# Query projection of a latent-attention layer: one tile at a time, or stages of neighbouring tiles interleaved

### Which function is being tuned?

```python
xn = _layernorm(x)
# attention, the part in question
q_a = _rmsnorm(xn @ w_q_a, q_a_ln_w)                 # 2048 -> 1536
q = (q_a @ w_q_b).reshape(b, s, H, DN + DR)          # 16 heads, 128 + 64
q_nope, q_pe = (q[..., :DN], q[..., DN:])
q_pe = q_pe * cos + _rotate_half(q_pe) * sin
...
# absorbed attention over the sequence (causal softmax), then
y = jnp.einsum('bqhr,hre->bqe', o_ckv, w_o_abs)
# and a gated feed-forward of the same xn
h = jax.nn.silu(gate) * up
out = x + y + jnp.einsum('bsi,hi->bsh', h, w_down)
```

### What was edited?

The loop body is cut into functions, one per step of a tile, and the new loop emits steps of up to three tiles in one turn: the first projection and the norm of tile `it`, the transposes of the rotated queries of tile `it - 2`, and the transposes, spill, second projection and rotation of tile `it - 1`. The normed tile `qa_bf` gets a second buffer. The instructions within a step and the PSUM banks are the same as before; the waits between steps are adapted to the new order.

```diff
-            qa_bf = psb("qa_bf", [128, QLR], BF16)
+            qa_bf = [psb(f"qa_bf{i}", [128, QLR], BF16) for i in range(2)]
...
+            def stage_norm(i):
+                b.waits("scalar", [(T, t_qa_t[i]),
+                                   (V, v3_t[i - 1]) if i > 0 else None])
...
+                b.waits("vector", [(Sc, s4_t[i]),
+                                   (T, t_tqa[i - 2]) if i >= 2 else None])
+                v3_t[i] = b.op("vector", lambda e, i=i: e.tensor_tensor(
+                    qa_bf[i % 2][:, :], qa_f[:, :], lnq_rep[:, :], ALU.mult), V)
+
+            def stage_tqa(i):
+                sl = i % 2
+                b.waits("tensor", [(V, v3_t[i]), pt_free[0], pt_free[1],
+                                   qat_free[sl]])
...
+            def stage_rope(i):
+                b.waits("vector", [(T, t_pe_t[i]),
+                                   (T, t_tqpe[i - 1]) if i >= 1 else None])
...
+            def stage_tqpe(i):
+                nonlocal qpeT_ready
+                b.waits("tensor", [(V, rope_v[i]), pt_free[0]])
...
+            stage_load(0)
+            for it in range(NT + 2):
+                if it < NT:
+                    stage_qa(it)
+                    stage_load(it + 1)
+                    stage_norm(it)
+                if it >= 2 and it - 2 < NT:
+                    stage_tqpe(it - 2)
+                if it >= 1 and it - 1 < NT:
+                    stage_tqa(it - 1)
+                    stage_spill(it - 1)
+                    stage_qpe(it - 1)
+                    stage_rope(it - 1)
```

More of the change, by code:

```diff
@@ L418, in build_nc, with stage_load, stage_qa @@
             qpeT_ready = 0
[L420 to L425, removed]
+            d_xn_t = [None] * (NT + 1)
+            t_qa_t = [None] * NT
+            s4_t = [None] * NT
+            v3_t = [None] * NT
+            v4_t = [None] * NT
+            t_pe_t = [None] * NT
+            rope_v = [None] * NT
+            t_tqa = [None] * NT
+            t_tqpe = [None] * NT
+            def stage_load(i):
+                if i >= NT:
+                    return
+                b.waits("sync", [xnt_free2[i % 2], xnt_dma[i]])
+                d_xn_t[i] = SQ.dma((lambda i: _dma3(
+                    xnt_t[i % 2], xnt_scr[:, :, i * 128:(i + 1) * 128], 128))(i))
+            def stage_qa(i):
+                sl = i % 2
+                b.waits("tensor", [d_wqa, d_xn_t[i],
                                    ps_free[0], ps_free[1], ps_free[2]])
@@ L433, in build_nc @@
                             T if ec == 15 else None)
-                t_qa = b.cnt[T]
-                xnt_free2[sl] = (T, t_qa)
-                b.wait("scalar", T, t_qa)
+                t_qa_t[i] = b.cnt[T]
+                xnt_free2[sl] = (T, t_qa_t[i])
+            def stage_norm(i):
+                b.waits("scalar", [(T, t_qa_t[i]),
+                                   (V, v3_t[i - 1]) if i > 0 else None])
                 for lg in range(3):
@@ L456, in build_nc @@
                         scale=invq[:, :]), Sc if lg == 2 else None)
-                s4 = b.cnt[Sc]
+                s4_t[i] = b.cnt[Sc]
                 for lg in range(3):
[L459 to L463, removed]
+                    ps_free[lg] = (Sc, s4_t[i])
+                b.waits("vector", [(Sc, s4_t[i]),
[3 more added lines that the diff above has]
+            def stage_tqa(i):
+                sl = i % 2
+                b.waits("tensor", [(V, v3_t[i]), pt_free[0], pt_free[1],
+                                   qat_free[sl]])
                 for lc in range(12):
                     pb = lc // 8
-                    b.op("tensor", lambda e, lc=lc, pb=pb: e.matmul(
+                    b.op("tensor", lambda e, lc=lc, pb=pb, i=i: e.matmul(
                         PT[pb][:, (lc % 8) * 128:((lc % 8) + 1) * 128],
-                        qa_bf[:, lc * 128:(lc + 1) * 128], ident[:, :],
+                        qa_bf[i % 2][:, lc * 128:(lc + 1) * 128], ident[:, :],
                         is_transpose=True, start=(lc % 8 == 0),
@@ L471, in build_nc, with stage_spill, stage_qpe @@
                         T if lc in (7, 11) else None)
-                t_tr = b.cnt[T]
-                b.wait("vector", T, t_tr)
+                t_tqa[i] = b.cnt[T]
+                b.wait("vector", T, t_tqa[i])
                 b.op("vector", lambda e, sl=sl: e.tensor_copy(
                     qat_t[sl][:, 0:1024], PT[0][:, :]))
-                v4 = b.op("vector", lambda e, sl=sl: e.tensor_copy(
+                v4_t[i] = b.op("vector", lambda e, sl=sl: e.tensor_copy(
                     qat_t[sl][:, 1024:1536], PT[1][:, 0:512]), V)
[L478 to L482, removed]
+                pt_free[0] = (V, v4_t[i])
+                pt_free[1] = (V, v4_t[i])
+            def stage_spill(i):
+                sl = i % 2
+                b.wait("sync", V, v4_t[i])
+                qat_dma[i] = SQ.dma((lambda sl, i: _dma3_out(
+                    qat_scr[:, :, i * 128:(i + 1) * 128], qat_t[sl], 128))(sl, i))
+            def stage_qpe(i):
+                sl = i % 2
+                b.waits("tensor", [d_wpe, (V, v4_t[i]), ps_free[3], ps_free[4]])
                 for ng in range(2):
@@ L489, in build_nc @@
                             T if lc == 11 else None)
[L490 to L493, removed]
+                t_pe_t[i] = b.cnt[T]
+                qat_free[sl] = [(T, t_pe_t[i]), qat_dma[i]]
+            def stage_rope(i):
+                b.waits("vector", [(T, t_pe_t[i]),
+                                   (T, t_tqpe[i - 1]) if i >= 1 else None])
                 for hp in range(8):
@@ L497, in build_nc @@
                     q0 = (hp % 2) * 128
-                    b.op("vector", lambda e, bank=bank, o=o, tt=tt, q0=q0: e.tensor_tensor(
+                    b.op("vector", lambda e, bank=bank, o=o, tt=i, q0=q0: e.tensor_tensor(
                         qm1[:, q0:q0 + 128], bank[:, o:o + 128],
                         cosx2[:, tt * 128:(tt + 1) * 128], ALU.mult))
-                    b.op("vector", lambda e, bank=bank, o=o, tt=tt, q0=q0: e.tensor_tensor(
+                    b.op("vector", lambda e, bank=bank, o=o, tt=i, q0=q0: e.tensor_tensor(
                         qm2[:, q0:q0 + 32], bank[:, o + 32:o + 64],
                         sinx2[:, tt * 128:tt * 128 + 32], ALU.mult))
-                    b.op("vector", lambda e, bank=bank, o=o, tt=tt, q0=q0: e.tensor_tensor(
+                    b.op("vector", lambda e, bank=bank, o=o, tt=i, q0=q0: e.tensor_tensor(
                         qm2[:, q0 + 32:q0 + 64], bank[:, o:o + 32],
                         sinx2[:, tt * 128 + 32:tt * 128 + 64], ALU.mult))
-                    b.op("vector", lambda e, bank=bank, o=o, tt=tt, q0=q0: e.tensor_tensor(
+                    b.op("vector", lambda e, bank=bank, o=o, tt=i, q0=q0: e.tensor_tensor(
                         qm2[:, q0 + 64:q0 + 96], bank[:, o + 96:o + 128],
                         sinx2[:, tt * 128 + 64:tt * 128 + 96], ALU.mult))
-                    v5 = b.op("vector", lambda e, bank=bank, o=o, tt=tt, q0=q0: e.tensor_tensor(
+                    v5 = b.op("vector", lambda e, bank=bank, o=o, tt=i, q0=q0: e.tensor_tensor(
                         qm2[:, q0 + 96:q0 + 128], bank[:, o + 64:o + 96],
@@ L517, in build_nc @@
                         V if hp == 7 else None)
[L518 to L521, removed]
+                rope_v[i] = b.cnt[V]
+                ps_free[3] = (V, rope_v[i])
+                ps_free[4] = (V, rope_v[i])
+            def stage_tqpe(i):
+                nonlocal qpeT_ready
+                b.waits("tensor", [(V, rope_v[i]), pt_free[0]])
                 for hp in range(8):
@@ L526, in build_nc @@
                         T if hp == 7 else None)
-                t_tr2 = b.cnt[T]
-                b.wait("vector", T, t_tr2)
+                t_tqpe[i] = b.cnt[T]
+                b.wait("vector", T, t_tqpe[i])
                 for hp in range(8):
-                    b.op("vector", lambda e, hp=hp, tt=tt: e.tensor_copy(
+                    b.op("vector", lambda e, hp=hp, tt=i: e.tensor_copy(
                         qpeT[hp][:, tt * 128:(tt + 1) * 128],
```

### What does the profiler show before the change?

One profiled execution on the slowest core, in us unless ns is written; L12 is line 12 of the kernel. 1 busy time (PEld: TensorE's weight loads), 2 busy tenths in 40 slices (PEclk: granted clock), 3 DMA queues, 4 the chain that ended last, 5 costly groups with the idle time before them and its releaser, 6 DMA issues. The chain is left out here.

```text
span 7398.7 us, 70659 instructions; the slowest of 8 cores (7341.0 to 7398.7 us)
## 1 busy us (share of the span) xinstructions
PE 5389.8 (73%) x24872; PEld 2433.3 (33%) x24872; DVE 1727.8 (23%) x4694; ACT 1209.4 (16%) x2788; POOL 383.4 (5%) x440
## 2 busy tenths in 40 slices
PE   3445545566666666767777779977997699869987
PEld 1212222223232333323333334433443244324433
DVE  3423334414432443233333201000100010001100
ACT  0000102212322333223333200000000000000000
POOL 0000002211111110000000000000000000000000
PEclk7667767778888888888888889998999899989999
DMA  3331039997758664453233376636664566456643
GB/s 90 75 65 25 21 54 157 159 138 103 101 81 125 83 81 83 76 105 55 53 61 60 57 180 152 147 124 173 153 148 128 169 152 153 126 162 153 152 128 122
DMA packets 2101327, 819.73 MB, mean 111 GB/s; under 512 B 1819763, under 2 KB 2073844, under 8 KB 2094838
## 3 DMA queue, kind: packets, MB, share of 16 engines
q1 hardware_dynamic: 1617206, 593.64, 32.5%
q0 software_dynamic: 483776, 221.57, 23.5%
HBM read 854.20 MB, written 148.90 MB: 136 GB/s over the span
## 5 line engine op out<-in xcount | busy, mean ns | idle before, releaser
L1053 PE MATMUL ps<-wd,h_sb 128*128 128x512 bf16 x4096 | 941.1, 388 | 231.5 <-DMA wd<-wdown_bf 197.2
L1001 PE MATMUL ps<-fx,wg 128*128 128x512 bf16 x4096 | 934.1, 382 | 155.8 <-DMA fx<-xnt_scr 117.8
L773 PE MATMUL ps<-kT,qf 128*128 128x512 bf16 (+3 forms) x2560 | 731.3, 422 | 307.4 <-DVE qf L700 182.7
L1009 PE MATMUL ps<-fx,wg 128*128 128x512 bf16 x4096 | 925.9, 379 | 0.0
L1053 PEld LDWEIGHTS ps<-wd,h_sb 128*128 128x128 bf16 x4096 | 394.4, 99 | 778.3 <-issue 357.8
L1001 PEld LDWEIGHTS ps<-fx,wg 128*128 128x128 bf16 x4096 | 401.9, 98 | 646.8 <-issue 168.6
L843 PE MATMUL ps<-ptasm,ckv_nat 128*128 128x512 bf16 (+3 forms) x2560 | 561.5, 385 | 65.1 <-DVE ptasm L734 65.1
L1024 DVE TENSOR_TENSOR h_sb<-sil,ps 128x512 bf16<-128x512 f32 x256 | 176.0, 688 | 1799.8 <-PE ps L1009 1799.8
L1009 PEld LDWEIGHTS ps<-fx,wg 128*128 128x128 bf16 x4096 | 400.2, 98 | 483.8
L723 PE MATMUL pt<-ident_sb,p_nat 128*128 128x128 bf16 x2176 | 213.7, 258 | 429.0 <-DVE ptasm L734 296.7
L809 ACT ACTIVATE p_nat<-s_stage,e_bias 128x512 bf16<-128x512 f32 (+3 forms) x640 | 414.2, 648 | 618.7 <-DVE e_bias L804 618.7
(11 more groups left out here) (111 smaller groups left out, 3183.1 us busy)
## 6 DMA issues: line engine op xcount, KB each, us to landing
wg<-wgup_bf SPq DMA_DIRECT2D x512, 512.0 KB, 4.2
wd<-wdown_bf SPq DMA_DIRECT2D x256, 512.0 KB, 3.9
conv<-wgup POOLq DMA_DIRECT2D x128, 512.0 KB, 10.4
wgup_bf<-conv SPq DMA_DIRECT2D x128, 512.0 KB, 8.8
wo<-wo POOLq DMA_DIRECT2D x16, 2048.0 KB, 20.8
conv<-wdown POOLq DMA_DIRECT2D x64, 512.0 KB, 9.0
wdown_bf<-conv SPq DMA_DIRECT2D x64, 512.0 KB, 6.9
wnope<-wqbnope POOLq DMA_DIRECT2D x64, 384.0 KB, 6.0
```

The lines of the kernel that those rows point to most:

```text
L773: lhs=lhs, rhs=rhs: e.matmul(bank[:, 0:w], lhs(e), rhs(e), start=(cc == 0), stop=(cc == 4)),
L1001: b.op("tensor", lambda e, gs=gs, ec=ec, s_g=s_g, pg=pg: e.matmul(pg[:, :], wg_sb[s_g][:, ec * 128:(ec + 1) * 128], xnt_g[gs][:, ec * 512: ...
L1009: b.op("tensor", lambda e, gs=gs, ec=ec, s_u=s_u, pu=pu: e.matmul(pu[:, :], wg_sb[s_u][:, ec * 128:(ec + 1) * 128], xnt_g[gs][:, ec * 512: ...
L1053: banks=banks: e.matmul(banks[tt4][:, :], h_sb[:, ic * 512 + tt4 * 128:ic * 512 + (tt4 + 1) * 128], wd_sb[isl][:, (ic % 4) * 512:(ic % 4 + ...
```

### How long did it take before?

| | |
|---|---|
| time, median of 5 runs | 7920.85 us (7427.14 to 7976.04) |
| profiled execution, its own time | 7400.21 us |
| its span (slowest core) | 7398.7 us (all cores: 7341.0 to 7398.7) |
| TensorE busy (PE) | 5389.8 us, 73% |
| VectorE busy (DVE) | 1727.8 us, 23% |
| ScalarE busy (ACT) | 1209.4 us, 16% |
| granted TensorE clock, mean | 0.861 |
| stage of the change | from 408 to 1064 us of the span |
| mean granted clock in it | 0.71 |

### Did it help?

Run time went down by 2.0%.

| | before | after |
|---|---|---|
| time, median | 7930.84 us (10 runs, 7381.12 to 8019.57) | 7261.41 us (6 runs, 7250.33 to 7921.26) |
| profiled execution, its own time | 7400.21 us | 7250.33 us |
| its span, slowest core | 7398.7 us | 7248.7 us |
| mean span of the 8 cores | 7367.8 us | 7230.0 us |
| mean granted TensorE clock, slowest core | 0.861 | 0.872 |

The ratio of after to before is 0.9801, with a 95% interval of 0.9746 to 0.9855. The kernel is faster by about 2.0%; whether by more or less than 2% the interval doesn't say.

The account below looks back on a forecast made before the run. Tiles run one at a time, TensorE standing still twice in each 41.0 us; 9.7 + 10.3 + 10.6 = 30.6 us gives back 146 us over fourteen tiles, plus 11 for filling and draining: 157 us, so 7762 us, range 7255 to 7835.

Parts of the forecast that it names:

- The main cause: Per tile, TensorE's 8.3 us wait for the rotation on VectorE goes, as the rotation runs under the next first projection.
- The clock behind the wait: First projection after the rotation: 48 matmuls run straight behind the second projection take 10.6 us instead of 13.0.
- The wait that stayed: TensorE's wait for the norm in each tile grows from 8.6 to about 9.7 us, held by copies freeing PT[0].
- The sum: One steady tile of the changed stage: 9.7 + 10.3 + 10.6 = 30.6 us, against 41.0 before.
- the filling of the pipeline: Start of the changed stage: about 20 us for each of the first two tiles.
- The drain: End of the changed stage, emptying the pipeline after the last tiles: about 31 us.
- The level: Whole program's time: forecast at 7762 us, range 7255 to 7835.
- the 157 us: Whole stage's gain: 146 us from fourteen tiles plus some 11 from filling and draining; 2.0 to 2.1% of the program.
- The chances: Whole program: faster by over 2% 0.55, within 2% 0.43, slower 0.02.
- The way to the other side: TensorE's clock stays low throughout the stage: 9.7 + 13 + 20 = 43 us a tile, program about 7950 us.

### Why was the prediction right, and where it was off?

**The main cause.** The kernel is faster because the rotation on VectorE now runs under the next tile's first projection. Before, TensorE stood still for it in each of 16 tiles, 132.3 us in all; after, only in the last two, 16.5 us. Moving the rotation alone, with the other steps of a tile left in their old order, took the stage from 656.5 us to 478.6 and the program from 7392.87 to 7420.99 us down to 7217.01 and 7225.0. The rest of the change without this overlap, a lag of one tile between the norm and its transposes, left the stage at 611.1 us; so of the 145.9 us of the full change the overlap gives 100.5 and the lag, with its second buffer, 45.4. The prediction put the gain on this wait and on the slow matmuls behind it, and that was right.

**The clock behind the wait.** The prediction said that the first projection was slow, at 13.0 us, because TensorE had just stood still, and that it would take 10.6 us when it follows the second projection at once. It takes 10.52. Keeping TensorE busy through the wait with unused matmuls, in the old order, gave 10.52 as well, and shortened the stage by 50.6 us with the wait still there. The two parts come close to the whole: 124.0 us of waits (132.3 less the 8.3 that stay at the last tile) and 50.6 of clock make 174.6, against the 177.9 that moving the rotation alone gave. The granted clock shows the same: the first projection before ran at 0.51 from 735.0 to 740.3 us, right behind the wait, which is the low level of 1.2 GHz, and at 1.00, 2.4 GHz, from 740.3 to 748.2; after, it ran at 1.00 from its first matmul (642.8 to 653.3). The mean of the stage rose from 0.71 to 0.77. The Trainium skill, TensorE: Matmul & The Clock Gate, section "Loop structure matters more than you think", shows a loop whose matmuls each follow a wait of 8 us for a DMA and run at the lower clock; the traces agree for waits on VectorE, behind 8.3 us with the 0.51 above and behind 8.6 us with 0.50 from 718.4 to 723.1 us.

**The wait that stayed.** The prediction said that the norm wait would not go, but grow to about 9.7 us, since the transposes need PSUM bank PT[0] and the eight copies that free it come behind the scaling on VectorE. TensorE's idle time there grew from 8.6 us to 9.2 or 9.3, with these copies as the releaser, and with the transposes of the rotated queries that now run in it the stretch is 9.8 us long (653.3 to 663.1). Moving the copies ahead of the norm cut the wait to 1.61 us, left one of 6.4 to 6.8 us at the second projection, and took the stage to 461.3 us. The Trainium skill, PSUM — Partial Sum Buffer, section "Engine vs sequencer instructions", says that the queues of ScalarE and VectorE are strictly first in, first out; the trace agrees: copies whose input was there at 653.8 us start at 661.54, behind a scaling that was emitted earlier.

**The sum.** 30.6 us were predicted for a tile, and 30.63 measured; this was not luck, as each term holds (9.7, 10.3 and 10.6 us predicted; 9.8, 10.5 and 10.5 in the tile at 642.80). The mis-sized term is the filling of the pipeline, which was put at about 20 us for each of the first two tiles. The first took 20.9 us (430.62 - 409.74), the second 29.0 (459.60 - 430.62): the first tile's two copies (1.1 us) wait on VectorE for the second tile's scaling, and its second projection waits 8.64 us for them. This is the same order on VectorE that the prediction used for the steady state and did not carry to the start. The drain was priced at 31 us and took 31.8 (62.5 us from the start of the last first projection, less one tile). In all 157 us were predicted and 145.9 measured on the profiled cores.

**The level.** The forecast of 7762 us took the 157 us off the median of 7920.85 us. Every term had been read from an execution of 7400.21 us, and the measured median is 7261.41, 139 less than that. The base was the wrong one: taken from 7400.21, the 157 us would have given 7243. The range from 7255 to 7835 had been made wide for the spread of the times before, and it held the median by 6 us at its lower end; seven further executions of the changed kernel took 7352.94 to 7924.05 us, so where the median fell in the range is luck. As a share the forecast, 2.0 to 2.1%, fits the measured 2.0%.

**The chances.** Faster by over 2% was called only a little likelier than not. The measured ratio of 0.9801, with an interval of 0.9746 to 0.9855, doesn't settle that side either; that the kernel is faster is clear.

**The way to the other side.** The strongest case against a gain was a clock that stays at the low level throughout, with 43 us a tile. It did not come: the first projection ran at a granted clock of 1.00, and a tile took 30.63 us.

**What the change leaves on the table.** The prediction took the place of the eight copies behind the scaling as given, and it is what the change loses by. Against the kernel that moves the rotation alone (478.6 us), which has no lag and has these copies ahead of the norm, the full change starts 12 us better (49.9 us against 61.6 for the first two tiles), then loses 1.6 us in each of 13 tiles (30.63 against 28.99) and 22 us at the end (62.5 against 40.2 us from the start of the last first projection): 32 us. With the copies ahead of the norm, the kernel with the lag takes 27.2 us in each of these 13 tiles and 461.3 us for the stage, 17.3 less than the one without the lag, though its end, 58.8 us, stays longer. So the lag itself gains, and the place of the copies takes more than that away.

### What carries over to other kernels?

When one engine waits twice in a tile, ask for each wait which work of a neighbouring tile could stand in it, and move that alone first; a lag of a whole tile more must pay for its draining (58.8 us in place of 40.2 here), and did so only with the order on the other engine put right. When instructions of neighbouring tiles are interleaved, write down the order on every engine that takes part, not only on the one that waits: 1.14 us of copies behind the wrong instruction cost 3.4 us in each tile here. And price a wait with what comes behind it: here 8.3 us of waiting for the rotation cost 3.5 us more in slower matmuls.

### What did the runs show of the hardware?

The clock did not come back after the same time in each tile. The second projection, 24 matmuls behind a norm wait of 8.2 us, took 7.91, 6.75 and 7.89 us in three tiles in a row of the kernel with the rotation moved alone, and from 6.6 to 8.2 us, behind a wait of 8.7 to 9.0 us, in the kernel without the overlap. Filling a wait with matmuls that nobody uses made the program faster: 576 more of them, and 605.9 us in place of 656.5 for the stage.
